# Moving a small store and two small loads per round to GpSimd's DMA queue, and reordering SyncE's bulk transfers, in an eight-core attention kernel

## The chip, the cores and the metric

The kernel runs on the eight cores of one Trainium2 chip. No core talks to another. Cores 0 to 3 work on the first batch, cores 4 to 7 on the second. The time is that of the slowest core, in device microseconds. Profiles are of one execution; all rows below are of one core of it, named in the view.

## The reference

```
x = x + attention_a(layernorm(x))        # 16 heads of 8, T = 1024, bias rel_emb[:, i - j + T - 1]
x = x + ffn(layernorm(x))
x = x + attention_b(layernorm(x))        # causal, 16 heads of 8, then out_proj
x = x + ffn(layernorm(x))
```

x is 2 x 1024 x 128 in float32. In `ffn` the number of rows that each head picks is 2 // 16 = 0, so it comes down to a second layernorm with gain and shift. The table of the bias has 511 entries a head, and larger indices are clamped to its last one, so only keys more than 512 positions after the query have a bias that differs from a constant.

## The kernel before

**Rounds.** Attention A runs in 16 rounds, n = 0 to 15. A round is one chunk c of 256 queries for one group g of 4 heads (`place_of`: rounds 0 to 7 alternate chunks 0 and 1 and take groups 0,0,1,1,2,2,3,3; rounds 8 to 11 are chunk 2, 12 to 15 chunk 3). A round has 16 slots (`step` in the program): for each of 8 key blocks jb and each r of 2, TensorE makes transposed scores k q (L649), ScalarE takes the exponential (L870), and one key block later TensorE multiplies them with v (`weigh`, L676). In chunk 0 the key blocks 4 to 7, in chunk 1 the blocks 6 and 7, also get their bias, by three matmuls with `hankel_p` (L658). Attention B of chunk c is woven into the later rounds, its chunk 3 stands behind them.

**Row maxima.** The exponential needs minus the row maximum, and it gets it as three extra rows of q against rows of ones in k (`FULL_ROWS`, 51 of 64 rows). For round n+1 TensorE makes the untransposed scores during round n (`score`, L627; the first ten of a round even one round earlier), VectorE takes their maxima, with the bias from `hankel` (L1073, L1080). Then `combine` lets GpSimd cut the maxima in three bf16 parts (`split_maxima`, L1262 to L1270, slot 5), TensorE transposes them (`maxima`, L634, slot 9), ScalarE moves them to `mx_rows` (L851), and `turn_maxima` on SyncE stores them to `m_rows` in HBM (L470), waits for the landing, and loads them in rows 48 to 50 of `q2` with two transfers (L475). TensorE waits for both at the first slot of round n+1 (`mx_loaded`).

**Order.** One list, `PROGRAM`, is walked by every engine, each doing its own items in that order. Bulk transfers all stand on SyncE's queue: `store_rows` (L432) writes the parts of q and k to HBM, `load_k` and `load_q` (L438, L446) fetch a group's rows, `load_bias` (L454) fetches `hankel`, `load_bias_parts` (L463) `hankel_p`. TensorE waits for `load_k(1)` and `load_q(1)` at slot 6 of round 0, for `hankel_p` of group 0 at slot 8 of round 0 and of group 1 at slot 8 of round 2.

**GpSimd** also makes the `rstd` of every layernorm (L1245), adds attention A to x (`add_attention`, L1276, slot 4), cuts k and q of attention B (`split`), and in rounds 1 to 3, behind its part of `combine`, clears and fills buffers for attention B (`later_constants`, L1349 to L1362).

Of the kernel before, what the change touches and what calls it, by code (L numbers as in the profile page):

```python
# [43 lines left out]
W = CB * P  # L44
QB = CB * OWN
GH = 4
GROUPS = H // GH
# [15 lines left out]
ROWS = SLOTS * DH  # L63
FULL_ROWS = ROWS + 3
# [16 lines left out]
PIECES = {"k0": slice(0, HALF), "k1": slice(HALF, T), "q0": slice(0, HALF), "q1": slice(HALF, T)}  # L81
# [3 lines left out]
def place_of(n):  # L85

    return (n % 2, n // 2) if n < BIASED else (n // GROUPS, n % GROUPS)
# [8 lines left out]
def score_units(n):  # L96
    if n == 0:

        return [("score", n, ib, h, kh) for kh in range(2) for h in range(GH) for ib in range(CB)]
    return [("score", n, ib, 2 * p + 1 - r, kh) for ib in range(CB) for p in range(2) for kh in range(2) for r in range(2)]  # L100
# [12 lines left out]
def program():  # L113

    extra = {}

    def at(slot, *items):
        extra.setdefault(slot, []).extend(items)

    for n in range(NG):  # L120
        s0 = NS * n
        if n + 1 < NG:
            later = score_units(n + 1)[EARLY:]
            for i, unit in enumerate(later):
                at(s0 + i, unit)
            at(s0 + max(len(later) - 1, 0), ("combine", n + 1))
            at(s0 + max(len(later) + 3, 6), ("maxima", n + 1))
        if n + 2 < NG:
            units, first = score_units(n + 2)[:EARLY], NS - EARLY
            for i, unit in enumerate(units):  # L130
                at(s0 + first + EARLY * i // len(units), unit)
        if n > 0:
            at(s0 + 4, ("turn", n - 1))

    for c in range(CH - 1):
        s0 = NS * DONE[c]
        for what, slot in AT_STEP.items():
            at(s0 + slot | 1, (what, c))
        for i, item in enumerate(attend_b(c)):
            at(s0 + B_FROM[c] + int(B_APART[c] * i) | 1, item)  # L140
    pieces = ("k0", "k1", "q0")
    out = [("ln_in",), ("keysT", 0), ("xT", 0), ("keysT", 1), ("k", 0), ("k", 1), ("cast", "k0", 0), ("q", 0)]
    out += cuts(pieces)[1:3] + [("xT", 1)] + cuts(pieces)[3:] + [("q", 1), ("warm", 5)]
    out += [("akrows", 0, 0), ("akrows", 1, 0), ("aqrows",), ("akrows", 0, 1), ("akrows", 1, 1)] + cuts(("q1",))
    ahead = score_units(1)[:EARLY]
    out += score_units(0) + [("combine", 0)] + ahead[:3] + [("maxima", 0), ("v",)] + ahead[3:]
    behind = []
    for n in range(NG):
        for jb in range(NB):
            for r in range(2):  # L150
                slot = NS * n + 2 * jb + r
                out.append(("step", n, jb, r))
                out += extra.pop(slot, ())
            behind.append((n, jb))
            if len(behind) > LAG:
                out += weigh(*behind.pop(0))
    for n, jb in behind:
        out += weigh(n, jb)
    rest = [item for slot in sorted(extra) for item in extra[slot]]
    c = CH - 1  # L160
    out += [("turn", NG - 1)] + rest + [("warm", 42)]
    out += [(what, c) for what in ("ln_x", "ln_keys", "ln_done", "yT", "kqv", "split")]
    out += [("warm", 10), ("qrows", c), ("krows", c, 0)]
    last = attend_b(c)
    return out + last[:2] + [("krows", c, 1)] + last[2:]
# [65 lines left out]
def layers(nc, x_in, wq, bq, wk, bk, wv, bv, rel, in_projT, out_projT, ln_g, ln_b, own_in, mask_in, out):  # L231
    with ExitStack() as ctx:
# [142 lines left out]
        def wait_taken(engine, unit):  # L375

            if unit[0] == "empty":

                engine.wait_ge(outT_made, unit[1] + 1)
                return  # L380
            engine.wait_ge(unit_moved if by_scalar(unit) else unit_used, TAKEN[unit])
# [22 lines left out]
        def _(sp):  # L404
# [16 lines left out]
            def store_rows(name, pieces, first, cols):  # L421

                rows, slots, i = (k_rows, K_SLOTS, 1) if name == "k" else (q_rows, Q_SLOTS, 0)
                for part in range(3):
                    for piece in pieces:
                        if part < 2:
                            sp.wait_ge(cast_made[piece], part + 1)
                        else:
                            sp.wait_ge(remainder_made[piece], 2)
                    for s in [s for s in range(SLOTS) if slots[s] == part]:  # L430
                        to = rows[first:, :, DH * s:DH * (s + 1), cols].rearrange("n h d t -> (n h) d t")
                        sp.dma_start(to, parts_all[i][DH * GH * first:, part, cols]).then_inc(rows_stored[name], 16)  # L432
# [31 lines left out]
                             bass.AP(rel_p_rows.tensor, g * GH * 3 * RPAD,  # L464
                                     [[1, P], [RPAD, 3 * GH], [1, FAR * P]])).then_inc(hankel_p_loaded[g % 2], 16)

            def turn_maxima(n):

                wait_taken(sp, ("maxima", n))
                sp.dma_start(m_rows[n].rearrange("a r p b t -> (a r p b) t"), mx_rows[n % 2][:, :])\  # L470
                  .then_inc(mx_stored, 16)
                sp.wait_ge(mx_stored, 16 * (n + 1))
                c, g = place_of(n)
                for r in range(2):
                    sp.dma_start(q2[64 * r + ROWS:64 * r + FULL_ROWS, 2 * g:2 * g + 2, W * c:W * (c + 1)],  # L475
                                 m_rows[n, :, r].rearrange("a p b t -> a p (b t)")).then_inc(mx_loaded, 16)

            def store_kb(c):

                sp.wait_ge(kq_split, c + 1)  # L480
# [22 lines left out]
            sp.wait_ge(rel_f_stored, 16)  # L503
            load_bias(0)
            store_rows("k", ("k0", "k1"), 1, slice(0, T))
            store_rows("q0", ("q0",), 1, PIECES["q0"])
            sp.wait_ge(rel_split, 2)
            sp.dma_start(rel_p_rows, rel_p[:, :, :]).then_inc(rel_p_stored, 16)
            sp.wait_ge(ones_stored, 16)
            load_k(1)  # L510
            load_q(1, "q0", rows_loaded[1])
            load_bias(1)
            store_rows("q1", ("q1",), 0, PIECES["q1"])
            for what, *args in PROGRAM:
                if what == "maxima":
                    n = args[0]
                    turn_maxima(n)
                    if n == 0:
                        sp.wait_ge(rel_p_stored, 16)
                        load_bias_parts(0)  # L520
                    if n in (0, 2):
                        load_k(n // 2 + 2)
                        load_q(n // 2 + 2, "q0", rows_loaded[n // 2 + 2])
                    elif n in (1, 3):
                        load_bias(n // 2 + 2)
                    elif n < 2 * GROUPS:
                        load_q(n - GROUPS, "q1", later_loaded[n - GROUPS])
                    if n == 0:
                        load_bias_parts(1)
                elif what == "step" and args in ([2, 0, 1], [4, 0, 1]):  # L530
                    load_bias_parts(args[0] // 2 + 1)
                elif what == "kstore":
                    store_kb(*args)
                elif what == "kload":
                    load_kb(*args)
                elif what == "ln_out_done":
                    store_out(*args)
# [692 lines left out]
        def _(pool):  # L1230
# [25 lines left out]
            def split_maxima(n):  # L1256
# [12 lines left out]
                wait_own()  # L1269
                nc.gpsimd.tensor_scalar(pt[:, 2, :], mx_rest[:, 1, :], -1.0, None, ALU.mult).then_inc(mx_split, 1)  # L1270

            def add_attention(n):
                c, g = place_of(n)
                wait_taken(pool, ("turn", n))
                at = x[:, CB * c:CB * (c + 1), 32 * g:32 * g + 32]
                nc.gpsimd.tensor_tensor(at, at, att[:, CB * c:CB * (c + 1), 32 * g:32 * g + 32], ALU.add)\  # L1276
                  .then_inc(attended, 1)
# [92 lines left out]
            for what, *args in PROGRAM:  # L1370
                if what == "combine":
                    split_maxima(*args)
                    later_constants(*args)
                elif what == "turn":
                    add_attention(*args)
                elif what == "ln_in":
                    for i in range(2):
                        make_rstd(P, NB // 2, NB // 2 * i)
                    first_constants()
                elif what == "remain" and args[0] == "q1":  # L1380
                    remain(*args)
                elif what == "ln_x":
                    make_rstd(P, CB)
                    add_shift(*args)
                elif what == "ln_keys":
                    make_rstd(P, CB)
                elif what == "ln_out":
                    make_rstd(QB, 1, CB)
                elif what == "split" and args[0] < CH - 1:
                    split(*args)  # L1390
# [39 lines left out]
```

## Time and profile before

| | us |
|---|---|
| median of 3 runs | 368.72 (367.6 to 369.25) |
| the profiled execution, its own time | 365.95 |
| spans of its cores | 356.7 to 363.2 |
| TensorE busy on the page's core | 310.1 (85%) |
| VectorE busy | 244.5 (67%) |
| ScalarE busy | 213.0 (59%) |
| GpSimd busy | 72.6 (20%) |

A span reaches from a core's first to its last instruction; the profiled execution lies 2.75 us above the longest span. A busy TensorE isn't TensorE at its peak, as its matmuls are pipelined. In the rows PE is TensorE, DVE VectorE, ACT ScalarE, POOL GpSimd, SPq the queue of SyncE.

### The profile page before, as it was taken

How to read it: one execution, taken by the hardware profiler on the slowest of the kernel's cores; microseconds unless marked ns; L12 is line 12 of the kernel's file. 1: busy time of each engine (PE TensorE's matmuls, PEld its weight loads, DVE VectorE, ACT ScalarE, POOL GpSimd, SP SyncE). 2: the span in 40 equal slices, each digit the busy share in tenths (PEclk: the TensorE clock that was granted, in tenths of full speed). 3: DMA queues.
4: the chain of work that ended last, by engine and by line, in shares of the span. 5: the costliest groups of instructions: out<-in, count | busy, mean ns of one | idle time of the engine just before them, and what ended most of it. 6: DMA issues, size and time to landing. Idle time of an engine off the chain costs nothing.

```text
span 363.1 us, 8308 instructions; the slowest of 8 cores (356.7 to 363.2 us)
## 1 busy us (share of the span) xinstructions
PE 310.1 (85%) x3221; PEld 133.3 (37%) x3221; DVE 244.5 (67%) x600; ACT 213.0 (59%) x427; POOL 72.6 (20%) x167
## 2 busy tenths in 40 slices
PE   5787679798989999999977997898898798897883
PEld 1431422232233333332434443333542344345661
DVE  6679573587688777869785788889669331422872
ACT  3450043466477576666765996687657889404860
POOL 6612035041810110103332210103041000110000
PEclk9995666989999999999989999999999999999997
DMA  6577498407434200000030300000012000000000
GB/s 125 105 244 153 130 214 182 137 3 141 104 119 137 84 0 27 2 22 3 2 88 2 82 11 7 1 3 3 2 38 55 5 3 2 5 0 2 2 2 4
DMA packets 21836, 20.44 MB, mean 56 GB/s; under 512 B 2402, under 2 KB 18482, under 8 KB 21798
## 3 DMA queue, kind: packets, MB, share of 16 engines
q1 hardware_dynamic: 21798, 19.93, 22.6%
q8 instruction: 25, 0.41, 0.5%
q14 instruction: 13, 0.11, 0.1%
HBM read 15.75 MB, written 4.17 MB: 55 GB/s over the span
## 4 chain that ended last, share of the span: by engine, by line
PE 40%; DVE 20%; issue 16%; DMA 12%; ACT 7%; POOL 4%; SPq 0%; POOLq 0%; ACTq 0%; DVEq 0%
DVE row_max L1073 11%; PE work L676 10%; DMA m_rows<-mx_rows 7%; PE work L649 6%; PE work L658 6%; PE work L627 4%; ACT probs L870 3%; DMA hankel_p<-rel_p_rows 3%; DVE work L1080 3%; DVE minus_bmax L1155 2%; PE work L792 2%; PE work L755 2%; DMA q<-m_rows 2%; PE work L767 1%; PE work L745 1%
## 5 line engine op out<-in xcount | busy, mean ns | idle before, releaser
L870 ACT ACTIVATE probs<-work 128x512 f32<-128x512 f32 x256 | 143.1, 601 | 70.8 <-PE work L658 35.5
L1073 DVE TENSOR_REDUCE row_max<-work 128x1 f32<-128x512 f32 (+1 forms) x240 | 143.3, 630 | 44.6 <-PE work L627 43.7
L627 PE MATMUL work<-k,q 48*128 48x512 bf16 x256 | 92.6, 408 | 4.2 <-DVE row_max L1073 2.3
L649 PE MATMUL work<-q,k 51*128 51x256 bf16 x512 | 86.3, 280 | 5.0 <-DMA q<-m_rows 4.9
L676 PE MATMUL work<-probs,v_aug 128*9 128x256 f32 x1024 | 82.3, 392 | 3.4 <-ACT outT L877 2.8
L649 PEld LDWEIGHTS work<-q,k 51*128 51x128 bf16 x512 | 27.1, 96 | 77.7 <-issue 37.6
L1155 DVE TENSOR_REDUCE minus_bmax<-work 128x1 f32<-128x256 f32 (+3 forms) x32 | 25.9, 816 | 19.9 <-PE work L746 15.6
L658 PE MATMUL work<-hankel_p,ident_b 128*128 128x512 bf16 (+1 forms) x144 | 35.9, 360 | 2.2 <-DMA hankel_p<-rel_p_rows 2.2
L1276 POOL TENSOR_TENSOR x<-x,att 128x64 f32<-128x64 f32 x16 | 5.1, 320 | 141.8 <-DVE att L1103 128.6
L1080 DVE CUSTOM_DVE_ANT_1 work<-work,hankel 128x512 f32<-128x512 f32 (+2 forms) x48 | 26.6, 560 | 9.0 <-PE work L627 9.0
L627 PEld LDWEIGHTS work<-k,q 48*128 48x128 bf16 x256 | 24.0, 95 | 16.4 <-DVE row_max L1073 7.0
L676 PEld LDWEIGHTS work<-probs,v_aug 128*9 128x9 f32 x1024 | 16.3, 88 | 32.8 <-ACT probs L870 17.1
L1245 POOL TENSOR_TENSOR rstd<-var_eps,minus_half 128x2 f32<-128x2 f32 (+2 forms) x14 | 10.3, 739 | 70.8 <-DVE var_eps L1004 60.8
L792 PE MATMUL work<-k2b 128*128 128x512 bf16 x71 | 18.8, 426 | 4.1 <-POOL k2b L1316 4.1
L940 ACT ACTIVATE xT<-work,minus_bmax 128x256 f32<-128x256 f32 (+3 forms) x16 | 12.7, 796 | 12.7 <-DVE minus_bmax L1155 12.7
L745 PE MATMUL work<-k2b,q2b 128*128 128x512 bf16 (+1 forms) x48 | 14.1, 349 | 5.8 <-ACT xT L940 2.4
L940 ACT ACTIVATE xT_keys<-work,minus_bmax 128x256 f32<-128x256 f32 (+3 forms) x16 | 12.8, 799 | 6.9 <-DVE minus_bmax L1155 6.6
L658 PEld LDWEIGHTS work<-hankel_p,ident_b 128*128 128x128 bf16 x144 | 10.4, 100 | 17.4 <-issue 11.1
L755 PE MATMUL work<-ident,xT_keys 128*128 128x128 f32 x80 | 11.9, 279 | 2.0 <-ACT xT L940 1.2
L755 PE MATMUL work<-ident,xT 128*128 128x128 f32 x80 | 11.9, 280 | 1.2 <-ACT xT L940 0.8
L792 PEld LDWEIGHTS work<-k2b 128*128 128x128 bf16 x71 | 7.5, 107 | 14.1 <-POOL k2b L1316 4.1
L851 ACT ACTIVATE mx_rows<-work 24x128 bf16<-24x128 f32 x16 | 4.1, 257 | 11.4 <-PE work L634 11.3
(142 smaller groups left out, 325.1 us busy)
## 6 DMA issues: line engine op xcount, KB each, us to landing
hankel_p<-rel_p_rows SPq DMA_DIRECT2D x4, 1536.0 KB, 13.0
hankel<-rel_f_rows SPq DMA_DIRECT2D x4, 1024.0 KB, 7.0
q<-q_rows SPq DMA_DIRECT2D x14, 96.0 KB, 2.2
k<-k_rows SPq DMA_DIRECT2D x6, 204.0 KB
k_rows<-parts SPq DMA_DIRECT2D x6, 192.0 KB
kb_rows<-kq_parts SPq DMA_DIRECT2D x18, 64.0 KB, 2.1
k2b<-kb_rows SPq DMA_DIRECT2D x6, 192.0 KB, 3.7
q_rows<-parts SPq DMA_DIRECT2D x6, 128.0 KB, 7.7
```

The source lines that it names most:

```text
L627: end(nc.tensor.matmul(ps[:, :], q2[rows, 2 * g + h // 2, q0:q0 + P], k2[rows, 2 * g + h // 2, HALF * kh:HALF * (kh + 1)], start=True, sto ...
L649: last = nc.tensor.matmul(dst[:, p], k2[rows, 2 * g + p, P * jb:P * (jb + 1)], q2[rows, 2 * g + p, W * c:W * (c + 1)], start=(p == 0), sto ...
L658: last = nc.tensor.matmul(dst[:, :, 0:P * blocks], ident_b[:, :], hankel_p[g % 2][:, r:GH:2, part, P * first:P * (first + blocks)], start= ...
L676: last = nc.tensor.matmul(acc[32 * h:32 * h + VW, 0:W], v_aug[:, jb, GH * g + h, :], probs[at % BUFS][:, r, W * p:W * (p + 1)], start=(jb ...
L745: nc.tensor.matmul(ps[:, k0:k1], q2b[c % 2][:, p, :], k2b[:, p, k0:k1], start=True, stop=True)
L755: last = nc.tensor.transpose(ps[:, P * jb:P * (jb + 1)], probs_b[p % 2][:, P * jb:P * (jb + 1)], ident[:, :])
L792: nc.tensor.matmul(ring[i % RING][:, :], zeros[:, 0:P], zeros[:, 0:HALF], start=True, stop=True)
L870: nc.scalar.activation(probs[at % BUFS][:, r, :], ring[s % RING][:, :], ACT.Exp).then_inc(exp_made, 1)
L940: nc.scalar.activation(probs_b[p % 2][:, 0:keys], ps_of(unit)[:, 0:keys], ACT.Exp, bias=minus_bmax[:, c % 2, p:p + 1]).then_inc(unit_moved, 1)
L1073: last = nc.vector.tensor_reduce(maxima[:, kh:kh + 1], ps[:, 0:near], AX.X, ALU.max)
L1080: last = nc.vector.tensor_tensor_reduce(out=far, in0=far, in1=bias, scale=1.0, scalar=LOWEST, op0=ALU.add, op1=ALU.max, accum_out=maxima[: ...
L1155: nc.vector.tensor_reduce(minus_bmax[:, c % 2, p:p + 1], ps_of(unit)[:, 0:W * (c + 1)], AX.X, ALU.max, negate=True).then_inc(bmax_made, 1)
```

## The change

Storing and loading the row maxima go from SyncE to GpSimd, as two items: the store at `maxima` (slot 9) and both loads at a new item `mload` (slot 11). `later_constants` moves from `combine` to behind `mload`. On SyncE the bias parts of group 0 are loaded ahead of k, q and `hankel` of group 1; the store of `q1` rows comes behind `maxima` of round 0; k and q of groups 2 and 3 are loaded at `maxima` 2 and 4, in place of 0 and 2; the bias parts of group 1 at the end of slot 1 of round 1, in place of at `maxima` 0.

```diff
             at(s0 + max(len(later) + 3, 6), ("maxima", n + 1))
+            at(s0 + max(len(later) + 5, 8), ("mload", n + 1))
...
-    out += score_units(0) + [("combine", 0)] + ahead[:3] + [("maxima", 0), ("v",)] + ahead[3:]
+    out += score_units(0) + [("combine", 0)] + ahead[:3] + [("maxima", 0), ("mload", 0), ("v",)] + ahead[3:]
...
             store_rows("k", ("k0", "k1"), 1, slice(0, T))
-            store_rows("q0", ("q0",), 1, PIECES["q0"])
             sp.wait_ge(rel_split, 2)
             sp.dma_start(rel_p_rows, rel_p[:, :, :]).then_inc(rel_p_stored, 16)
+            store_rows("q0", ("q0",), 1, PIECES["q0"])
+            sp.wait_ge(rel_p_stored, 16)
+            load_bias_parts(0)
             sp.wait_ge(ones_stored, 16)
             load_k(1)
             load_q(1, "q0", rows_loaded[1])
             load_bias(1)
-            store_rows("q1", ("q1",), 0, PIECES["q1"])
             for what, *args in PROGRAM:
                 if what == "maxima":
                     n = args[0]
-                    turn_maxima(n)
+                    wait_taken(sp, ("maxima", n))
                     if n == 0:
-                        sp.wait_ge(rel_p_stored, 16)
-                        load_bias_parts(0)
-                    if n in (0, 2):
-                        load_k(n // 2 + 2)
-                        load_q(n // 2 + 2, "q0", rows_loaded[n // 2 + 2])
+                        store_rows("q1", ("q1",), 0, PIECES["q1"])
+                    elif n in (2, 4):
+                        load_k(n // 2 + 1)
+                        load_q(n // 2 + 1, "q0", rows_loaded[n // 2 + 1])
                     elif n in (1, 3):
                         load_bias(n // 2 + 2)
-                    elif n < 2 * GROUPS:
+                    if GROUPS <= n < 2 * GROUPS:
                         load_q(n - GROUPS, "q1", later_loaded[n - GROUPS])
-                    if n == 0:
-                        load_bias_parts(1)
-                elif what == "step" and args in ([2, 0, 1], [4, 0, 1]):
+                elif what == "step" and args in ([1, 0, 1], [2, 0, 1], [4, 0, 1]):
                     load_bias_parts(args[0] // 2 + 1)
...
+            def store_maxima(n):
+
+                wait_taken(pool, ("maxima", n))
+                pool.dma_start(m_rows[n].rearrange("a r p b t -> (a r p b) t"), mx_rows[n % 2][:, :])\
+                    .then_inc(mx_stored, 16)
+
+            def load_maxima(n):
+
+                pool.wait_ge(mx_stored, 16 * (n + 1))
+                c, g = place_of(n)
+                for r in range(2):
+                    pool.dma_start(q2[64 * r + ROWS:64 * r + FULL_ROWS, 2 * g:2 * g + 2, W * c:W * (c + 1)],
+                                   m_rows[n, :, r].rearrange("a p b t -> a p (b t)")).then_inc(mx_loaded, 16)
...
                 if what == "combine":
                     split_maxima(*args)
+                elif what == "maxima":
+                    store_maxima(*args)
+                elif what == "mload":
+                    load_maxima(*args)
                     later_constants(*args)
```

## Rows read from the trace of the kernel before

**Rows 1.** Spans and mean granted TensorE clock of two cores

```profile
core 2: 363.2 us, clock 0.950
...
core 5: 356.7 us, clock 0.954
```

**Rows 2.** Chain that ended last, core 2, 36 to 100 us, by line

```profile
by line: DMA m_rows<-mx_rows 31.8%; DMA hankel_p<-rel_p_rows 15.8%; PE work L676 10.8%; PE work L658 9.3%; PE work L649 8.7%; DMA q<-m_rows 8.3%; PE work L627 4.9%; ACT probs L870 3.2%; issue 2.1%; SPq L475 1.6%; PE work L686 1.6%; ACT mx_r
```

**Rows 3.** TensorE's timeline, core 2: start, duration, in brackets idle before it

```profile
45.33 0.39 PE L649 MATMUL work<-q,k 51*128 51x256 bf16 x1 [1.70 <-DMA q<-m_rows]
...
53.83 0.56 PE L658 MATMUL work<-hankel_p,ident_b 128*128 128x256 bf16 x3 [1.95 <-DMA hankel_p<-rel_p_rows]
...
69.86 0.28 PE L649 MATMUL work<-q,k 51*128 51x256 bf16 x1 [2.73 <-DMA q<-m_rows]
...
85.87 0.28 PE L649 MATMUL work<-q,k 51*128 51x256 bf16 x1 [0.68 <-DMA q<-m_rows]
...
101.72 0.28 PE L649 MATMUL work<-q,k 51*128 51x256 bf16 x1
...
115.32 0.28 PE L649 MATMUL work<-q,k 51*128 51x256 bf16 x1
```

**Rows 4.** SyncE's queue, core 2: start of issue, its duration, the transfer

```profile
30.63 4.97 SPq L432 DMA_DIRECT2D q_rows<-parts  x6
36.60 0.32 SPq L470 DMA_DIRECT2D m_rows<-mx_rows  x1
43.08 0.56 SPq L475 DMA_DIRECT2D q<-m_rows  x2
43.69 0.38 SPq L463 DMA_DIRECT2D hankel_p<-rel_p_rows  x1
...
56.49 4.01 SPq L470 DMA_DIRECT2D m_rows<-mx_rows  x1
67.12 0.55 SPq L475 DMA_DIRECT2D q<-m_rows  x2
```

**Rows 5.** Stretches of core 2 by granted clock: PE, PEld, DVE, ACT, POOL busy (count), clock, DMA share, GB/s

```profile
43.90:50.70 6.80, 5.37 (x39) 1.96 (x40) 6.15 (x21) 3.15 (x6) 0.08 (x1) 0.50 0.69 154
...
54.10:61.00 6.90, 6.90 (x30) 1.56 (x27) 2.14 (x4) 1.94 (x4) 4.95 (x4) 0.51 1.05 233
```

**Rows 6.** TensorE's timeline, core 5: first slots of rounds 0, 1 and 2

```profile
44.17 0.70 PE L649 MATMUL work<-q,k 51*128 51x256 bf16 x2
...
64.31 0.28 PE L649 MATMUL work<-q,k 51*128 51x256 bf16 x1 [2.30 <-DMA q<-m_rows]
...
79.02 0.28 PE L649 MATMUL work<-q,k 51*128 51x256 bf16 x1
```

**Rows 7.** SyncE's queue, core 2: rounds 2, 4 and 11

```profile
79.35 0.30 SPq L470 DMA_DIRECT2D m_rows<-mx_rows  x1
...
109.06 0.30 SPq L470 DMA_DIRECT2D m_rows<-mx_rows  x1
110.33 0.55 SPq L475 DMA_DIRECT2D q<-m_rows  x2
...
218.88 0.31 SPq L470 DMA_DIRECT2D m_rows<-mx_rows  x1
```

**Rows 8.** Round 9 on core 2, timeline of several engines, 184 to 191 us

```profile
187.21 0.71 POOL L1245 TENSOR_TENSOR rstd<-var_eps,minus_half 128x2 f32<-128x2 f32 x1 [1.79 <-DVE var_eps L1007]
187.74 0.56 SPq L475 DMA_DIRECT2D q<-m_rows  x2
...
189.74 0.28 PE L649 MATMUL work<-q,k 51*128 51x256 bf16 x1
```

**Rows 9.** TensorE's timeline, core 2: first slot of round 11

```profile
224.17 0.28 PE L649 MATMUL work<-q,k 51*128 51x256 bf16 x1
```

**Rows 10.** GpSimd's timeline, core 2: the longest of its constants, then its next work

```profile
92.39 6.92 POOL L1359 MEMSET k2b<- 128x8192 bf16 x1
...
105.92 0.32 POOL L1276 TENSOR_TENSOR x<-x,att 128x64 f32<-128x64 f32 x1 [6.08 <-DVE att L1103]
```

More of the change, by code:

```diff
@@ L465, in load_bias_parts @@
                                      [[1, P], [RPAD, 3 * GH], [1, FAR * P]])).then_inc(hankel_p_loaded[g % 2], 16)
[L467 to L476, printed above, removed]
             def store_kb(c):
```

## The prediction

> **What bounds the kernel now.** I read the views in this order. The list of cores first [rows 1]: core 2 needs 363.2 us and core 5 only 356.7, with the same program and nearly the same clock, so some 6.5 us of a slow core's time isn't work. Then the chain that ended last, for 36 to 100 us alone [rows 2]: 31.8% of this stretch is the store of the maxima, 15.8% the bias parts, 8.3% the loads of the maxima. In these 64 us transfers set the pace, in a kernel whose page says TensorE 85% busy. Then TensorE's own timeline [rows 3]: it stands still four times, 1.70, 1.95, 2.73 and 0.68 us, 7.06 in all, thrice for the maxima of rounds 0 to 2 and once for `hankel_p`. After round 2 the rounds are even: from the first slot of round 2 to that of round 3 takes 15.85 us, the next 13.60 [rows 3]. The reader is to see in SyncE's queue [rows 4] why: a small store issued at 36.60 is answered at 43.08, as six stores of q1 (30.63 to 35.60) and the loads ahead of them stand on the same queue; the bias parts of group 0, needed in slot 8, are issued behind it, at 43.69, and TensorE gets them at 53.83, 10.1 us later; the next store takes 4.01 us merely to be issued and 10.6 until the loads can follow.
>
> The clock makes it worse. From 43.9 to 50.7 and from 54.1 to 61.0 the granted clock is 0.50 and 0.51, that is 1.2 GHz [rows 5]; the second stretch follows the 1.95 us stop, and in it TensorE is busy all 6.90 us. So the cost isn't the stops alone. Rounds 0 and 1 took 85.87 - 45.33 = 40.54 us where two even rounds take 15.85 + 13.60 = 29.45: 11.1 us too many.
>
> **What the change does to the head.** Four edits have one answer, namely that round 0 to 2 no longer wait.
> The bias parts of group 0 are issued ahead of k, q and `hankel` of group 1, that is near 27 us instead of 43.69. With the longest time of their row, 10.1 us, they land at 37 to 38, over 13 us ahead of 51.9, when TensorE asked. Even doubled they aren't late. What they push back is k and q of group 1, and `hankel` 1. Before, all that stood ahead of the first store of maxima had landed by 43.08 [rows 4], and k and q were first in line. With 10.1 us more even the last of it is there by 53; I put k and q near 40 and `hankel` 1 near 46. They are asked for from slot 6 of round 0 on, 5 us or more into it, so near 50. Cover there is some 10 and 4 us.
> The q1 stores, k and q of group 2 and the bias parts of group 1 leave the stretch 30 to 50 us. The latter go out with `hankel` 2 behind `maxima` 1, near 55; even at 10.1 us for each [rows 4] they are there by 76, and round 2 asks for them in its slot 8, near 85. The later group loads are moved by less than two rounds and are asked for one to two rounds on.
> The six issues of q1 rows (4.97 us, [rows 4]) now stand on SyncE behind `maxima` 0, where nothing but `hankel` 2 follows, 13 us later.
> The maxima's store of round 1 no longer stands behind the loads issued from 43.69 on.
>
> For the size I don't add up stops but take a core which had fewer. Core 5 had no stop for `hankel_p`: its round 0 starts at 44.17, its round 1 at 64.31 with 2.30 of waiting [rows 6]. Without that wait round 0 takes 17.84 us, 1.99 over the even 15.85, which is the price of the slow clock at its start. Of the early stop at 45.33 I give 0.70 of the 1.70 back (bounds 0 and 1.70, as the queue is still full of bulk at 36.6). Core 2 then starts round 0 at 44.63, round 1 at 44.63 + 17.84 = 62.47, round 2 at 62.47 + 13.60 = 76.07, instead of 85.87. **The head gains 9.8 us.** The tail is the same on both cores, 363.2 - 85.87 = 277.3 and 356.7 - 79.02 = 277.7 [rows 1, 3, 6], so core 5, which also started round 1 late and slow, comes out at the same 353.4: all cores meet there.
>
> Were round 0 at the full clock too (1.99) and the whole early stop gone (1.00 more), the head would gain 12.8.
>
> **What the new way of the maxima costs.** Nothing in this trace is issued by GpSimd, so the price is bound from both sides. What counts is the time from `mx_rows` to TensorE's first slot of the round. On SyncE with a quiet queue the store takes 1.27 us until the loads are issued (109.06 to 110.33, [rows 7]) and the loads 2.0 us (187.74 to the wait's end at 189.74, [rows 8]): 3.3 in all, the lower end. The upper end is the same path under bulk, 79.35 to 85.87 in round 2, 6.5 us [rows 3, 7]. GpSimd has to do something for each of three transfers; its small instruction with the longest time is `rstd`, 0.71 us [rows 8], against 0.30 a transfer on SyncE [rows 7]. Counting 0.65 more for each of the three I take 5.2 us, nearer to the loaded row than to the quiet one.
>
> What there is to spend: in round 4 from 109.06 to 115.32, 6.3 us [rows 3, 7], and the same in 2 and 6; the odd rounds 3, 5 and 7 have two more. In round 11 it is 218.88 to 224.17, 5.3 us [rows 7, 9], and rounds 12 and 14 are like it. So at 5.2 us TensorE waits in none of them, but with next to nothing over. Waits do come in three places. In round 9 the list puts the `rstd` of the keys' layernorm between store and loads, and it ends at 187.92 [rows 8]; loads at 2.0 + 2 x 0.65 = 3.3 after that are there at 191.2, 1.5 us after 189.74. Round 8 has the same order three us earlier in its slots, 0.5 by the same reckoning. In rounds 2 and 4 k and q of a group go out at the same moment, 0.5 us together. **Sum 2.5 us of new waits.** At the lower end it is 0; at 6.5 us a round it is 0.2 in each of three early rounds, 1.2 in each of 11, 12 and 14, 2.8 in round 9 and 0.5 in round 8: 7.5.
>
> Against this SyncE's queue had `kb_rows` stores ahead of the maxima of rounds 9, 10 and 14, a wait that goes; I give nothing for it, as only round 9's wait of under half a microsecond hung on it.
>
> GpSimd's own work moves too: `later_constants` now stands behind the loads. The longest one, 6.92 us from 92.39 [rows 10], would start some 3.5 us later than the store it follows at 93.4, so near 97, and end by 104.7 with its small neighbours. The next item is at 105.92. It costs nothing, with 1.2 us over; without this cover the split of the next maxima is late and TensorE stops at slot 9.
>
> Sum: -9.8 + 2.5 = -7.3 us. Span 363.2 - 7.3 = 355.9, own time 365.95 - 7.3 = 358.7. The median of the runs shown is 2.8 above the profiled execution; I take the difference off the median: 368.7 - 7.3 = **361.4 us**.
>
> **Rules weighed.** In the trace a small store took 6.5 and 10.6 us behind bulk [rows 2, 4]. The Trainium skill (DMA: Bandwidth & Descriptors, Queues, rings and completion order) says that each DMA engine goes round between the queue rows that have work, packet by packet; by that a store on a row of its own waits for packets and not for megabytes. The same page (Issuing engines are not separate DMA queues) says that starting transfers from several engines saves only their issue time; taken strictly it speaks for the first rival below. It also puts the fixed part of a GpSimd transfer at about 2.0 us; an estimate from that page is 2.0 for the store and 2.0 for the loads, with one more issue some 5 us, and the sum would be the same within 0.5.
>
> **Rivals.**
> First, the transfers share the engines whatever the queue, so the maxima of rounds 0 and 1 are as late as before. For it: the DMA share is 0.69 to 1.05 while they wait [rows 5]. Against it: round 1's store takes over 4 us to be issued, which is a full queue and not a slow engine. Then only the stop for `hankel_p` goes, 1.95, with the slow clock behind it some 2.0, less 0.7 for waits in round 9: 3.2 gained, 365.5 us.
> Second, the other side: GpSimd's path takes 9 us a round, since writing its descriptors is held up by VectorE. Place: the first slot of every round. Price by the room above: 2.7 in each of rounds 2, 4, 6 and 8, 0.7 in 3, 5 and 7, over 4 in 9, 2.3 in 10, 3.7 in 11, 12 and 14, 1 in 13: 31 us, so 368.7 - 9.8 + 31 = 390. It turns the sign from 7.0 us a round on, where the same sum is 9.5. For it: nothing was ever issued there; against it: VectorE's big items, `row_max`, read `work`, which TensorE writes, and GpSimd's own instructions between them show no long ones.
> The Trainium skill (SBUF — State Buffer, the box on DVE blocking a DMA) tells of a GpSimd transfer that takes 3.1 us instead of 0.62 while VectorE copies float32 between SBUF places; three in a row would be this rival, and the trace has few such copies in the rounds.
> Third, all goes well: no new waits, and some of the slow clock at round 0's start goes too. -9.8 - 1.5 = -11.3, 357.4 us.
>
> **Chances.** The forecast 0.62, the first rival 0.14, the second 0.08, the third 0.16. Range 356.0 to 366.5: below, the 12.8 of the best head without new waits; above, the 7.5 us of waits, 368.7 - 9.8 + 7.5 = 366.4, which holds the first rival too. Out of it lies the second, and a part of each tail. The measurement tells 0.5%, 1.8 us, from no change: faster below 366.9. Faster is 0.62 + 0.16 and half of the first rival, with the rest of it the same or just so: 0.85, 0.07, 0.08.
>
> **What would show it.** No wait of TensorE for `hankel_p`; round 0 starting near 44.6, round 1 near 62.5 and round 2 near 76 on every core; no slow clock between 51 and 100; cores within 1.5 us; loads of the maxima at `mload` landed 5 us after `mx_rows`, TensorE waiting at round 9 about 1.5. I am wrong if TensorE waits for the maxima at most rounds, if GpSimd's split comes late in round 4, or if k and q of group 1 stop TensorE in slot 6 of round 0.

## The result, and the profile after

The change makes the kernel slower: 401.48 us (median of 4 runs, 397.14 to 403.04) against 368.99 before on the same chip, a ratio of 1.087 with an interval of 1.078 to 1.096. The forecast was 361.4 with a range of 356.0 to 366.5. The nearest case was the second rival, 390 us, but not by its mechanism, which would have slowed the quiet rounds too. In some executions of an eight-core program one die or both run slower at a lower clock, whatever the kernel: the medians include them, the ratios leave them out.

The waits of TensorE on the slowest core, core 0 with a span of 397.9 us (engine, line, what it waited for, us in total, times, longest), and behind the dots a row of core 2 before:

```profile
PE work L637 <- DMA q<-m_rows: 29.0, 7, 7.5
PE work L622 <- POOL mx_parts L1258: 8.2, 6, 2.1
...
PE work L634 <- POOL mx_parts L1270: 6.2, 5, 1.9
```

L637 is the old L649, L622 the old L634. For the maxima core 2 had 5.11 us before, in three of the stops of [rows 3]; the wait for `hankel_p` is gone from the list. No core waits for k or q of a group. The timeline of TensorE on this core, to be read against [rows 3]; the last row is the first slot of round 9:

```profile
49.25 0.39 PE L637 MATMUL work<-q,k 51*128 51x256 bf16 x1 [5.92 <-DMA q<-m_rows]
...
72.80 0.39 PE L637 MATMUL work<-q,k 51*128 51x256 bf16 x1 [6.88 <-DMA q<-m_rows]
...
95.49 0.39 PE L637 MATMUL work<-q,k 51*128 51x256 bf16 x1 [7.47 <-DMA q<-m_rows]
...
116.20 0.28 PE L637 MATMUL work<-q,k 51*128 51x256 bf16 x1 [0.91 <-DMA q<-m_rows]
...
137.43 0.39 PE L637 MATMUL work<-q,k 51*128 51x256 bf16 x1 [4.90 <-DMA q<-m_rows]
...
216.68 0.28 PE L637 MATMUL work<-q,k 51*128 51x256 bf16 x1 [1.40 <-DMA q<-m_rows]
```

Five rounds in a row start late, and round 2 starts at 95.49 where 76 was forecast and 85.87 was had. GpSimd's timeline says what the transfers took. The answer to a store is the start of the loads behind it, with the idle time in brackets:

```profile
36.57 0.80 POOL L1263 DMA_DIRECT2D m_rows<-mx_rows  x1 [1.02 <-ACT mx_rows L839]
44.12 1.15 POOL L1271 DMA_DIRECT2D q<-m_rows  x2 [6.75 <-DMA m_rows<-mx_rows]
...
57.54 0.60 POOL L1263 DMA_DIRECT2D m_rows<-mx_rows  x1 [1.56 <-ACT mx_rows L839]
67.21 1.12 POOL L1271 DMA_DIRECT2D q<-m_rows  x2 [9.07 <-DMA m_rows<-mx_rows]
...
81.95 0.60 POOL L1263 DMA_DIRECT2D m_rows<-mx_rows  x1 [1.01 <-ACT mx_rows L839]
...
248.69 0.60 POOL L1263 DMA_DIRECT2D m_rows<-mx_rows  x1 [1.84 <-ACT mx_rows L839]
250.64 1.12 POOL L1271 DMA_DIRECT2D q<-m_rows  x2 [1.35 <-DMA m_rows<-mx_rows]
```

The last two rows are a quiet round: 1.95 us from issue to answer, 2.3 with the 0.3 between ScalarE's end and the issue. Round 1's took 9.7 (6.7 to 10.6 over the cores), about as slow as on SyncE (10.6, [rows 4]). And the loads issued at 67.21 have TensorE waiting until 72.80: from the end of `mx_rows` at 57.25 that path took 15.6 us. SyncE's queue shows what went out beside it:

```profile
57.28 0.38 SPq L455 DMA_DIRECT2D hankel<-rel_f_rows  x1
57.70 0.51 SPq L464 DMA_DIRECT2D hankel_p<-rel_p_rows  x1
81.68 0.68 SPq L439 DMA_DIRECT2D k<-k_rows  x2
82.41 1.13 SPq L447 DMA_DIRECT2D q<-q_rows  x2
87.50 0.38 SPq L464 DMA_DIRECT2D hankel_p<-rel_p_rows  x1
```

Both wait for the same event, the moved maxima, so SyncE's bulk starts 0.26 us ahead of GpSimd's store, at 57.28 and at 81.68. Before, `turn_maxima` kept SyncE until the store had landed and the loads were issued, and bulk could only follow. At 87.50 the bias parts go out, 0.9 us ahead of the loads of round 2's maxima.

Three smaller items. The granted clock is at its lower level, 1.2 GHz, behind the long stops, also behind round 9's, where it wasn't before (columns as in [rows 5]):

```profile
91.00:104.70 13.70, 9.21 (x62) 2.59 (x63) 6.25 (x20) 4.83 (x9) 3.13 (x14) 0.50 0.36 97
217.30:227.60 10.30, 9.23 (x47) 5.00 (x47) 3.05 (x6) 4.54 (x12) 0.91 (x2) 0.50 0.01 2
```

GpSimd's clearing of `k2b`, behind loads that are themselves late, ends so late that the next split holds TensorE in slot 9 of round 3 for longer than it did (last row, core 2 before):

```profile
114.80 6.94 POOL L1361 MEMSET k2b<- 128x8192 bf16 x1
...
124.11 0.22 PE L622 MATMUL work<-ident_b,mx_parts 128*24 128x128 bf16 x1 [2.13 <-POOL mx_parts L1258]
...
108.45 0.22 PE L634 MATMUL work<-ident_b,mx_parts 128*24 128x128 bf16 x1 [0.95 <-POOL mx_parts L1270]
```

Of the 2.13 us some 1.2 are new.

And the end is longer. The last store of `out`, on core 0 here, is issued at this time of a span of 397.9:

```profile
394.06 0.47 SPq L484 DMA_DIRECT2D out<-x_own  x1
```

That is 3.8 us from its issue to the end of the span. On core 0 before, it was this in 363.1:

```profile
360.89 0.47 SPq L494 DMA_DIRECT2D out<-x_own  x1
```

2.2 us, so 1.6 us are added where nothing of the change stands in the code. It is so in every kernel below: 3.8 us on all cores of the seven that issue from GpSimd, 2.2 on all cores of the ten that don't, those with the maxima on ScalarE's queue among them.

To compare many kernels I use the start of each round (its first exponential), as a mean over the eight cores:

| us | first | round 0 | 1 | 2 | 3 | 4 | 5 | 6 to 15 | from round 15's start to the end |
|---|---|---|---|---|---|---|---|---|---|
| before | 45.5 | 22.3 | 15.1 | 15.9 | 13.6 | 15.8 | 13.6 | 153.1 | 65.4 |
| after | 49.9 | 22.7 | 22.2 | 18.8 | 21.0 | 17.9 | 13.6 | 157.6 | 67.1 |

("6 to 15" is from the start of round 6 to that of round 15.) Of the 30.5 us added between the means, 24.3 lie ahead of round 5.

### The profile page after: what moved, and what is told of

It reads as the page before. It is cut to its first block, busy times and chain, and to the rows that moved or that the text cites. A ratio compares the mean times of both kernels' runs of the same rounds, so it can differ in the third digit from the quotient of the medians.

```text
span 397.9 us, 8321 instructions; the slowest of 8 cores (384.8 to 397.9 us)
## 1 busy us (share of the span) xinstructions
PE 322.6 (81%) x3221; PEld 136.6 (34%) x3221; DVE 245.8 (62%) x600; ACT 214.2 (54%) x427; POOL 100.5 (25%) x215
## 4 chain that ended last, share of the span: by engine, by line
PE 40%; DMA 17%; issue 16%; DVE 14%; POOL 7%; ACT 5%; POOLq 0%; ACTq 0%; DVEq 0%
DMA m_rows<-mx_rows 10%; PE work L664 10%; DVE row_max L1061 8%; DMA q<-m_rows 7%; PE work L637 7%; PE work L615 5%; PE work L646 4%; ACT probs L858 2%; DVE work L1068 2%; PE work L743 2%; PE work L780 2%; DVE minus_bmax L1143 2%; POOL k2b L1361 1%; POOL q L1271 1%; PE work L733 1%
## 5 line engine op out<-in xcount | busy, mean ns | idle before, releaser
L637 PE MATMUL work<-q,k 51*128 51x256 bf16 x512 | 91.3, 293 | 29.1 <-DMA q<-m_rows 29.0
L615 PE MATMUL work<-k,q 48*128 48x512 bf16 x256 | 97.5, 427 | 4.2 <-DVE row_max L1061 2.1
L664 PE MATMUL work<-probs,v_aug 128*9 128x256 f32 x1024 | 86.8, 410 | 2.4 <-ACT outT L865 1.8
L637 PEld LDWEIGHTS work<-q,k 51*128 51x128 bf16 x512 | 27.8, 97 | 106.6 <-issue 36.6
L646 PE MATMUL work<-hankel_p,ident_b 128*128 128x512 bf16 (+1 forms) x144 | 34.7, 350 | 0.0
L1271 POOL DMA_DIRECT2D q<-m_rows x32 | 18.1, 568 | 49.1 <-DMA m_rows<-mx_rows 48.8
L1233 POOL TENSOR_TENSOR rstd<-var_eps,minus_half 128x2 f32<-128x2 f32 (+2 forms) x14 | 10.3, 739 | 60.1 <-DVE var_eps L992 52.3
L780 PE MATMUL work<-k2b 128*128 128x512 bf16 x71 | 18.4, 420 | 4.1 <-POOL k2b L1318 4.1
L733 PE MATMUL work<-k2b,q2b 128*128 128x512 bf16 (+1 forms) x48 | 14.9, 367 | 5.1 <-ACT xT L928 2.4
L1263 POOL DMA_DIRECT2D m_rows<-mx_rows x16 | 10.0, 628 | 25.4 <-ACT mx_rows L839 25.3
L646 PEld LDWEIGHTS work<-hankel_p,ident_b 128*128 128x128 bf16 x144 | 10.2, 98 | 14.7 <-issue 10.6
```

The source lines that it names most:

```text
L615: end(nc.tensor.matmul(ps[:, :], q2[rows, 2 * g + h // 2, q0:q0 + P], k2[rows, 2 * g + h // 2, HALF * kh:HALF * (kh + 1)], start=True, sto ...
L637: last = nc.tensor.matmul(dst[:, p], k2[rows, 2 * g + p, P * jb:P * (jb + 1)], q2[rows, 2 * g + p, W * c:W * (c + 1)], start=(p == 0), sto ...
L646: last = nc.tensor.matmul(dst[:, :, 0:P * blocks], ident_b[:, :], hankel_p[g % 2][:, r:GH:2, part, P * first:P * (first + blocks)], start= ...
L664: last = nc.tensor.matmul(acc[32 * h:32 * h + VW, 0:W], v_aug[:, jb, GH * g + h, :], probs[at % BUFS][:, r, W * p:W * (p + 1)], start=(jb ...
L780: nc.tensor.matmul(ring[i % RING][:, :], zeros[:, 0:P], zeros[:, 0:HALF], start=True, stop=True)
L1271: pool.dma_start(q2[64 * r + ROWS:64 * r + FULL_ROWS, 2 * g:2 * g + 2, W * c:W * (c + 1)], m_rows[n, :, r].rearrange("a p b t -> a p (b t) ...
```

## The experiments

Ratios are against the kernel before, on the same chip. A round's time is from its start to the next one's, as in the table, so a late start of round n+1 counts in round n.

**One part alone.** First the new bulk order with the maxima on SyncE, as they were:

```diff
-                    wait_taken(sp, ("maxima", n))
+                    turn_maxima(n)
...
-                elif what == "maxima":
-                    store_maxima(*args)
-                elif what == "mload":
-                    load_maxima(*args)
```

> The new order of SyncE's bulk transfers, with the maxima stored and loaded by SyncE itself, as before, ahead of each round's bulk. Theory 1 (collision: the loss comes from bulk that SyncE issues at the very moment of the store, because it no longer waits for the maxima to land): here SyncE waits for them again, rounds 2 to 4 run at 13.6 to 15.9 us, and only round 0 starts late behind the bulk; 360 to 368 us. Theory 2 (GpSimd's queue is slow by itself): the same, as that queue is gone. Theory 3 (the new order of the bulk is what hurts): it stays slow, 385 us or more, with waits of TensorE in rounds 1 to 4.

Measured 386.16 us, 1.047 (1.041 to 1.054). It fits the number of theory 3 but not its place: rounds 1 and 3 run at 13.8 and 13.6, and rounds 2 and 4 at 25.1 and 25.5. TensorE's timeline on core 2, in round 2:

```profile
89.59 0.58 PE L626 MATMUL work<-k,q 48*128 48x512 bf16 x1 [5.19 <-DMA q<-q_rows]
```

and SyncE's queue there:

```profile
73.77 0.32 SPq L471 DMA_DIRECT2D m_rows<-mx_rows  x1
77.30 0.57 SPq L476 DMA_DIRECT2D q<-m_rows  x2
77.91 0.69 SPq L439 DMA_DIRECT2D k<-k_rows  x2
78.65 0.83 SPq L447 DMA_DIRECT2D q<-q_rows  x2
79.59 0.39 SPq L464 DMA_DIRECT2D hankel_p<-rel_p_rows  x1
```

k and q of group 2 are there 11.7 us after the issue, and round 2 asks for them in its slot 6, at 84.40, 6.5 us after it. In the full change this stop isn't there on any core: k and q go out without waiting for the maxima, and rounds 2 and 4 start late anyway.

Then GpSimd's queue with the old bulk order (the loop over `PROGRAM` of SyncE as before, only `turn_maxima(n)` replaced by the wait):

> The maxima on GpSimd's queue, with SyncE's bulk in the old order, but no longer held back until the maxima have landed. Theory 1 (collision): as slow as the full change or slower, 390 to 405 us, with waits of 4 us and more in the rounds whose bulk goes out at their store (0 to 5). Theory 2 (GpSimd's queue slow by itself): 380 to 400 us, but with waits in the quiet rounds 9 to 15 too. Theory 3 (order): near 370 us.

389.02 us, 1.055 (1.050 to 1.060), in theory 2's range and just under theory 1's; it doesn't part them. Round 0 starts at 52.3, rounds 1 and 2 take 19.4 and 18.4, and rounds 6 to 15 take 158.9 against 153.1. The two parts alone cost 17 and 20 us, the full change 32.

**Bulk held back** until the maxima have landed in q2:

```diff
-                    wait_taken(sp, ("maxima", n))
+                    sp.wait_ge(mx_loaded, 32 * (n + 1))
```

> The full change, but SyncE waits until the maxima of the round have landed in q2 before it issues that round's bulk. Theory 1 (collision): most of the loss of rounds 1 to 4 is gone, waits at the start of rounds 2 and 4 under 1 us, 368 to 378 us; what is left is round 0's start and some 5 to 8 us in rounds 9 to 15 and at the end. Theory 2 (GpSimd's queue slow by itself): waits of 3 us and more stay in rounds 1 to 4, 390 us or more. Theory 3 (order): 390 us or more.

395.18 us, 1.072 (1.067 to 1.077): a miss for theory 1. Its mechanism is seen, as rounds 1 and 3 fall from 22.2 and 21.0 to 15.8 and 13.7, but k and q go out later still, and rounds 2 and 4 rise to 28.4 and 27.2. So two causes trade against each other.

**Another queue.** Maxima on ScalarE's queue (`act.dma_start` behind `move_maxima`, the loads at `mload`):

> The full change, but the maxima stored and loaded on ScalarE's queue, one that the hardware serves, so that the bulk still goes out at the moment of the store. Theory 1 (collision): it collides there too, stores and loads of rounds 1 to 4 take 5 us and more, 385 to 400 us, a little under the full change as the quiet rounds are quicker. Theory 2 (GpSimd's software queue slow by itself): the maxima get through in 4 us or less, 360 to 370 us.

378.56 us, 1.027 (1.022 to 1.032). Between the theories.

**Late k and q: why?** First, on the reorder alone, they go out where they did:

```diff
-                    elif n in (2, 4):
-                        load_k(n // 2 + 1)
-                        load_q(n // 2 + 1, "q0", rows_loaded[n // 2 + 1])
+                    if n in (0, 2):
+                        load_k(n // 2 + 2)
+                        load_q(n // 2 + 2, "q0", rows_loaded[n // 2 + 2])
```

> The new bulk order with the maxima on SyncE, except that k and q of groups 2 and 3 go out at the maxima of rounds 0 and 2, as before the change. Theory A (what cost 9 us in each of rounds 2 and 4 of the reorder alone is k and q arriving late, 12 us after their issue against 6 to 10 us of room): both rounds go back to 15.9 us, and the time falls from 386 by 17 to 19 us, to 366 to 370. Theory B (the bias parts that now go out at the start of the round are what holds these rounds): rounds 2 and 4 keep most of the 9 us, 380 us or more.

368.34 us, 0.997 (0.993 to 1.000). Rounds 2 and 4 are at 16.6 and 16.2: theory A. The lateness is the whole loss of the reorder. Without it round 0 starts 5.2 us later than before and rounds 0 and 1 take 6.7 us less (16.7 and 14.0): the forecast's gain is there, and the late start eats most of it.

A hint on why they take 12 us stands in the stretches of core 2 in the reorder alone: first the burst, then its end.

```profile
82.00:88.00 6.00, 2.39 (x25) 0.75 (x25) 3.02 (x11) 2.03 (x4) 2.80 (x7) 1.00 1.11 233
88.00:92.00 4.00, 2.41 (x16) 0.56 (x16) 1.29 (x2) 1.09 (x2) 4.00 (x1) 0.60 0.25 78
```

At the end of the burst the rate falls to 78 GB/s at a share of 0.25, as if some engines still had a queue and the others none. k is loaded 51 partitions high, the other bulk loads 48 or 128. The next edit cuts that load:

```diff
-                    sp.dma_start(k2[TILE * r:TILE * r + FULL_ROWS, 2 * g:2 * g + 2, :], src[r][0:FULL_ROWS])\
-                      .then_inc(rows_loaded[g], 16)
+                    for rows in (slice(0, ROWS), slice(ROWS, FULL_ROWS)):
+                        sp.dma_start(k2[TILE * r + rows.start:TILE * r + rows.stop, 2 * g:2 * g + 2, :], src[r][rows])\
+                          .then_inc(rows_loaded[g], 16)
...
-                    pe.wait_ge(rows_loaded[g], 64)
+                    pe.wait_ge(rows_loaded[g], 96)
```

On the reorder alone, k and q late:

> The new bulk order with the maxima on SyncE, k and q late as in the change, but each load of k, 51 rows high, cut in one of 48 rows and one of 3. Theory C (a transfer 51 rows high runs on few of the 16 DMA engines, and the DMA rate of 70 GB/s at the end of each burst is the queue of those engines): k and q are there some 5 us sooner, waits in rounds 2 and 4 fall from 5 to under 1 us each, 368 to 376 us. Theory D (the loads are late because all cores share the memory): no change from 386 us.

361.90 us, 0.980 (0.975 to 0.986): 24 us faster than the same without the cut, better than expected, rounds 1 to 6 all at 13.6 and 16.2, and no wait for k or q left on any core. On the kernel before:

> The kernel before with only the load of k cut in 48 and 3 rows. Theory C (51 rows run on few engines): the store of round 1's maxima, answered after 10.6 us, no longer stands behind the few engines' queue; TensorE's wait of 2.7 us at round 1 goes, and the time falls by 2 to 6 us, to 363 to 367. Theory D (memory shared by the cores): no change, 369 us.

363.51 us, 0.985 (0.978 to 0.992). Round 1's store is answered after 6.3 us, and SyncE's queue shows it (core 6; compare 56.49 and 67.12 in [rows 4]):

```profile
55.49 0.31 SPq L471 DMA_DIRECT2D m_rows<-mx_rows  x1
61.80 0.55 SPq L476 DMA_DIRECT2D q<-m_rows  x2
```

On the full change:

> The full change with the load of k cut in 48 and 3 rows. Theory C: stores and loads of the maxima in rounds 2 and 4, which share the time with k, take 3 to 4 us instead of 6 to 7, and k is no longer late: rounds 1 to 4 lose 10 to 15 us less, 385 to 392 us; rounds 1 and 3, where bias tables collide, stay slow. Theory D: no change, 401 us.

387.78 us, 1.047 (1.039 to 1.054). Rounds 2 and 4 are at 18.6 and 16.2, rounds 0, 1 and 3 at 23.9, 17.8 and 15.8: the collision is left. So the queue of the maxima, unheld, is worth by the ratios (1.047 and 0.980) some 24 us.

The Trainium skill (DMA: Bandwidth & Descriptors, Why a DMA increments its semaphore by 16 and not by 1) says that a transfer gets the largest number of engines, up to 16, that divides the sizes of both sides' slowest dimension. Worked out by that rule, 51 rows get 3 and 48 get 16. The runs agree in the time; which engines a packet ran on isn't in the trace.

**What GpSimd's queue costs when it is protected.** Held and cut, k and q late:

> The full change, with SyncE's bulk held until the round's maxima have landed, and k cut in 48 and 3 rows; k and q stay late. Against the same with the maxima on SyncE (361.9 us) only the queue differs. Theory 1 (GpSimd's queue is mainly slow when bulk goes out beside it): rounds 1 to 4 run at 13.6 to 16.5 us, and it costs what the quiet rounds and the end show, some 6 us: 366 to 371 us. Theory 2 (GpSimd's queue is slow everywhere): 375 us or more.

374.62 us, 1.018 (1.012 to 1.024), above what theory 1 gave and just under theory 2's 375. Then the same pair with k and q early, first on SyncE:

> Maxima on SyncE, the new bulk order but k and q of groups 2 and 3 at the maxima of rounds 0 and 2, k cut. With the cut the late place costs nothing any more, if theory C is the whole of it: 361 to 363 us, as with k and q late. If lateness still costs, 358 to 360.

362.01 us, 0.985 (0.980 to 0.990), the first of its two cases. And on GpSimd, held and cut:

> The full change with bulk held until the maxima have landed, k cut, and k and q early. Against the same with the maxima on SyncE (362.0 us) only the queue of the maxima differs. If the quiet rounds and the end are all that GpSimd's queue costs (1.6 us at the end, 1 us each in rounds 13, 14 and 1 or 2 more in round 0 to 3), 367 to 370 us. If the held version's 374.6 us came from the queue and not from late k and q, it stays at 374.

370.78 us, 1.006 (1.003 to 1.010). Beside the queue only the place of the constants differs. So some 9 us are what GpSimd's queue costs when it is protected: by the means over the cores round 1 loses 3.3 and round 2 2.2, rounds 13 and 14 1.1 each, the end 1.5. The 5.5 of rounds 1 and 2 aren't the quiet price alone: the bulk waits for the slower loads, goes out later (62.10 against 57.88 on core 2) and meets the next store.

**Is it the kind of queue?** ScalarE's queue with k cut:

> The full change with the maxima on ScalarE's queue and k cut in 48 and 3 rows; bulk goes out at the moment of the store. Against the same on GpSimd's queue (387.8 us) only the kind of queue differs. If a queue of its own is enough when the hardware serves it, 358 to 363 us; if bulk on the same 16 engines holds up any small transfer, 370 to 380 us; if the two kinds of queue are held up alike, 385 us.

366.90 us, 0.994 (0.987 to 1.000), between the first two cases; by the ratios 3 to 5 us over SyncE's (0.980 with k and q late, 0.985 with them early). Round 1's store is answered quickly (core 1, its queues and then TensorE):

```profile
56.76 0.38 SPq L456 DMA_DIRECT2D hankel<-rel_f_rows  x1
56.77 0.37 ACTq L954 DMA_DIRECT2D m_rows<-mx_rows  x1
57.19 0.55 SPq L465 DMA_DIRECT2D hankel_p<-rel_p_rows  x1
...
59.17 1.17 ACTq L962 DMA_DIRECT2D q<-m_rows  x2
...
67.82 0.39 PE L638 MATMUL work<-q,k 51*128 51x256 bf16 x1 [2.42 <-DMA q<-m_rows]
```

2.4 us, with bulk issued at the same moment. But the loads behind it then meet that bulk, and TensorE has them 8.7 us after their issue: 11.1 us for the path from the store's issue. The next run sends that bulk 4 us ahead (`sp.wait_ge(score_made, 6)`, then `load_bias(2)` and `load_bias_parts(1)`, at the end of slot 5 of round 0).

> Maxima on ScalarE's queue, k cut, and the 2.5 MB of hankel 2 and the bias parts of group 1 sent in slot 6 of round 0 in place of slot 9, so that they flow when the store of round 1 is issued. If a hardware queue of its own shields the small store, it still takes about 2.4 us to the loads and the time stays at 366.9. If nothing shields it from bulk that already flows, it takes 7 us or more, as in round 0, TensorE waits 2 to 5 us at round 1, and the time rises to 369 to 373 us.

368.24 us, 1.000 (0.997 to 1.003), a little under the range of the second case; round 0 takes 20.5 us in place of 18.4. Core 5, SyncE's queue, then ScalarE's and TensorE:

```profile
52.60 0.38 SPq L456 DMA_DIRECT2D hankel<-rel_f_rows  x1
53.02 0.51 SPq L465 DMA_DIRECT2D hankel_p<-rel_p_rows  x1
```

```profile
56.57 0.31 ACTq L958 DMA_DIRECT2D m_rows<-mx_rows  x1
...
63.79 0.63 ACTq L966 DMA_DIRECT2D q<-m_rows  x2
...
68.09 0.39 PE L642 MATMUL work<-q,k 51*128 51x256 bf16 x1 [0.93 <-DMA q<-m_rows]
```

Now the store takes 7.2 us and the loads 4.3: 11.5, about the same path. A queue of its own didn't shield the maxima on either kind of queue, whichever of the transfers met the bulk. Holding the bulk behind them did: with k cut and the maxima on SyncE (k and q early, core 2) round 1's store is answered after 1.3 us (55.99 to 57.27). GpSimd is worse by a further amount: 15.6 us for the path in the full change, 14.7 with k cut (core 2, 56.53 to 71.25). Its store is issued 0.3 us after `mx_rows`, behind SyncE's first bulk, and in the quiet round answered 0.65 us later than SyncE's (1.95 against 1.27 to 1.30). How much of the difference to ScalarE's 11 is this order and how much the kind of queue stays open.

**The moved constants.** `later_constants(*args)` back behind `split_maxima(*args)`, all else as in the held version with k and q early:

> The same as the run before, with GpSimd's constants back behind its part of combine. If the moved constants cost nothing, as the prediction had it, no change within 1 us. If they hold up the next split of the maxima, 2 us or more faster. If back at combine they hold up GpSimd's store instead (6.9 us of clearing stand between split and store of round 3), slower by 2 to 5 us.

376.88 us, 1.022 (1.015 to 1.029), 6 us slower. With GpSimd's store in the list, this move is needed: otherwise clearing stands between split and store. GpSimd's timeline there, on core 7, in round 0:

```profile
54.05 5.25 POOL L1352 MEMSET parts<- 128x3072 bf16 x2
59.24 1.85 POOL L1354 MEMSET q2b<- 128x1024 bf16 x2
61.03 0.60 POOL L1264 DMA_DIRECT2D m_rows<-mx_rows  x1
```

**The best version.** Maxima on SyncE, the new place of the bias parts, k and q early, k cut, and `load_bias(1)` moved behind the maxima of round 0:

```diff
             load_q(1, "q0", rows_loaded[1])
-            load_bias(1)
...
                     if n == 0:
+                        load_bias(1)
                         store_rows("q1", ("q1",), 0, PIECES["q1"])
```

> The same, with hankel of group 1 issued behind the maxima of round 0 in place of ahead. Theory: round 0 starts late (48.0 us against 45.5 before) as its maxima stand behind 1 MB more of bulk on SyncE's queue. Then round 0 starts 2 to 4 us sooner, and VectorE still gets the table in time: 357 to 360 us. If the table comes too late, its wait in round 0 takes it back: 362 us.

359.76 us, 0.978 (0.974 to 0.982). Round 0 starts at 44.8 in place of 47.5. It beats the kernel before by 8.6 us and the changed one by 42.

## Why the prediction was wrong

**What bounds the kernel** was read rightly: waits for transfers in rounds 0 to 2, a slow clock behind them, an even tail. The 40.5 us of rounds 0 and 1, against 29.5 for even ones, come down to 31.0 in the best version (17.4 + 13.6). The 17.84 us for round 0 and 13.60 for round 1, taken from core 5, were met within 1 us by the reorder alone (17.0 and 13.8).

**"`hankel_p` no longer late"** held: no wait for it in any of the runs told above with the new order.

**"They are asked for one to two rounds on"** is the step that failed in the bulk's order. From `maxima` 2, slot 9 of round 1, to slot 6 of round 2 are 13 slots, about 11 us. In the reorder alone 4.1 of them go to the store and the loads of the maxima (73.77 to 77.91), 6.5 are left, and the load needs 11.7. It was priced at nothing; alone it costs 17 us. In the changed kernel TensorE never stops for k or q; there k's load costs by what it does to the maxima beside it, and cutting it gives back some 14 us (401.5 to 387.8). The profile's page had no landing time beside k, and I took the cover for granted instead of bounding it. The row that would have told is in [rows 4]: the store that stands behind k and the bias parts is answered after 10.6 us.

**"0.5 us together"** for k and q going out at the same moment as the maxima is the step that made the kernel slower: it failed by far, and so did leaving rounds 1 and 3 without a price and putting the upper end of the path at 6.5 us. That row came from a queue on which bulk stood behind the maxima; beside bulk the path took 15.6 us in round 1, and TensorE's stops for the maxima are 29.0 us on core 0 (5.92 of them at round 0) in place of 5.11 on core 2. I saw that SyncE's wait for the landing went, but counted it only as a gain. It was also what kept each round's bulk behind its maxima. Rounds 1 to 4 lost 7.1, 2.9, 7.4 and 2.1 us, the slow clock behind the stops included. The first rival had this place but gave the waits their old size, below what they could be, as bulk had now moved to the very moment of the store.

**"Round 0 starts at 44.63"** failed: 49.9, where the reorder alone has 50.8. Putting the bias parts, k, q and `hankel` all ahead of 36.6 us puts them in front of round 0's maxima. With k cut it is 47.5, and with `hankel` moved behind as well (best version) it starts at 44.8.

**The quiet price, 5.2 us**, was about right: the store is answered 2.3 us after `mx_rows`, and TensorE has the loads 2.5 after their issue (304.37 to 306.90 on core 0), 4.8 in all. But not every late round is quiet. That stop is in round 14, forecast without one: its store was answered only after 3.95 us, with `kb_rows` stores issued just before, and TensorE waited 1.49. Round 9's forecast wait of 1.5 was 1.40 in the row above and 2.47 on core 2; the slow clock behind it wasn't counted, nor were the 1.6 us at the end.

**The constants** cost nothing while the loads are in time; the 1.2 us of room were gone once the loads were late, and TensorE stopped 2.13 us at slot 9 in place of 0.95, as the prediction said of that case. In the held run with k and q early the stop was 0.96 on core 2, what it had been before the change, and moved back to `combine` the constants cost 6 us.

**The rule on packets.** From the rule of the Trainium skill (DMA: Bandwidth & Descriptors, Queues, rings and completion order) that an engine goes round between queue rows packet by packet, the prediction took that a store on a row of its own waits for packets and not for megabytes. That reading wasn't borne out for GpSimd (9.7 us beside 2.5 MB) nor for ScalarE in full flow (7.2); only ScalarE's 2.4 us beside bulk of the same moment fits it. The other rule it weighed, that another issuing engine saves only issue time (Trainium skill, DMA: Bandwidth & Descriptors, Issuing engines are not separate DMA queues), fits better: the whole path took 11 us on ScalarE's queue whether or not the bulk had a head start. On GpSimd's it took 3 to 4 us more, so the issuing engine wasn't without effect.

## What to carry to other kernels

A wait on a queue may be an order: before you move it to another engine, list what stood behind it and will now start at the moment that the small transfer needs. A load that moves later is priced by its landing under load against the slots left, never by the distance in rounds. And look at the end of a burst: a DMA rate that falls to a fraction and stays there says that one transfer has few engines, and its height in partitions is the first thing to look at.

## What the hardware showed that I had not expected

- Cutting a load 51 partitions high in 48 and 3 took 24 us off one kernel (386.2 to 361.9) and 6 off the kernel before, more than any reordering did.
- A kernel that issues transfers from GpSimd ends 1.6 us later: 3.8 us from the last issue to the end of the span against 2.2, in seven kernels against ten.
- A 6 KB store with 2.5 MB or more of bulk issued ahead of it took 7 to 11 us: 10.6 on SyncE's own queue, 7.2 on ScalarE's (bulk 4 us ahead), 9.7 on GpSimd's (bulk 0.26 us ahead). Issued together with the bulk, ScalarE's took 2.4, and then the two 3 KB loads behind it took 8.7.
